# Attention and mixture-of-experts block: the order of the projection steps in a stage, and the place of the W load in the queue

### Which function is being tuned?

```python
# x: (2, 1024, 128); _layernorm without gain or bias
def attn(x):                                  # 16 heads of 64
    q, k, v = jnp.split(x @ W_qkv, 3, axis=-1)
    score = jnp.einsum('bihd,bjhd->bijh', q, k) / 64 ** 0.5
    wmat = jax.nn.softmax(causal(score), axis=2)
    return jnp.einsum('bijh,bjhd->bihd', wmat, v).reshape(b, l, 1024) @ W_out

x = x + _layernorm(attn(_layernorm(x)))
x = x + _layernorm(ffn(_layernorm(x)))        # top-1 of 8 experts, 128 -> 512 -> 128
```

### What does the change do?

In an even stage the list of steps has another order: `Q0` to `Q3` stand ahead of more of the maxima and scores than before. In the sync engine's list the load of the next `W` is issued at step `S9` instead of `S0`, which is behind `stack_k` of the same stage.

```diff
@@ step_order
-    even = "M0 M1 M2 Q0 M3 M4 Q1 M5 S0 C0 S1 Q2 M6 S2 M7 S3 Q3 M8 S4 S5 O0 S6 M9 S7 S8 M10 S9 M11 O1 B0 R0 S10 S11"
+    even = "M0 M1 Q0 M2 Q1 M3 S0 C0 Q2 M4 S1 M5 Q3 S2 M6 S3 M7 S4 M8 S5 O0 S6 M9 S7 S8 M10 S9 M11 O1 B0 R0 S10 S11"
     odd = "M0 M1 T0 T1 M2 M3 Y0 M4 V0 M5 S0 S1 M6 V1 S2 M7 S3 S4 O0 S5 M8 M9 C0 S6 M10 Y1 S7 S8 M11 O1 S9 R0 S10 B0 S11"
@@ body of the sync engine
                         b1 = (r // 2 + 1) % 2
-                        if r in (0, 2) and (kind, i) == ("S", 0) and name != "last":
+                        if r in (0, 2) and (kind, i) == ("S", 9) and name != "last":
 
                             b = r // 2
                             sp.wait_ge(full["V"], 4 * p + 2 * b + 2)
                             sp.dma_start(W[:, b], w_slice(p + 1)).then_inc(w_loaded[b], 16)
```

### What does the profiler show before the change?

How to read it: one execution, slowest core, us unless ns; L and a number is a source line. 1 busy time by engine, 2 the same in 40 slices (tenths; PEclk the granted TensorE clock), 3 DMA queues, 4 the chain that set the end, 5 groups by cost and what they waited for, 6 DMA issues and landing times. The chain is left out here.

```text
span 695.4 us, 17363 instructions
## 1 busy us (share of the span) xinstructions
PE 563.9 (81%) x5898; PEld 457.4 (66%) x5899; DVE 468.3 (67%) x1376; ACT 330.9 (48%) x725; POOL 382.3 (55%) x387
## 2 busy tenths in 40 slices
PE   1797989898998989999999989898999726029890
PEld 1445777777786877778786868777778715029780
DVE  7685868686868787777868687877876475104562
ACT  1443636454646556564646465565644324015550
POOL 8005657474767676555667676755559540531344
PEclk9778999999999999999999999999999965559996
DMA  4423223141404050513324050505120040563530
GB/s 113 91 61 88 64 65 82 40 93 37 100 18 106 20 117 0 125 27 91 67 59 102 16 125 1 117 1 124 36 73 3 25 123 2 217 175 120 178 122 13
DMA packets 36275, 52.83 MB, mean 76 GB/s; under 512 B 4193, under 2 KB 24196, under 8 KB 36241
## 3 DMA queue, kind: packets, MB, share of 16 engines
q1 hardware_dynamic: 34704, 49.21, 27.6%
q0 software_dynamic: 1536, 3.19, 1.3%
HBM read 12.66 MB, written 6.90 MB: 28 GB/s over the span
## 5 line engine op out<-in xcount | busy, mean ns | idle before, releaser
L348 POOL TENSOR_TENSOR probs_lo<-probs 128x1024 f16<-128x1024 f32 (+2 forms) x250 | 279.2, 1148 | 5.3
L529 ACT ACTIVATE probs<-banks 128x512 f32<-128x512 f32 (+3 forms) x384 | 171.4, 489 | 124.7 <-PE banks L605 120.6
L591 PE MATMUL banks<-K,T 128*128 128x512 f32 (+3 forms) x384 | 148.0, 424 | 31.5 <-DMA K<-K 28.7
L343 POOL TENSOR_SCALAR_AFFINE_SELECT probs<-probs 128x512 f32<-128x512 f32 x64 | 41.0, 641 | 210.9 <-ACT probs L529 210.9
L413 DVE CUSTOM_DVE_ANT_0 junk<-banks,mask_rows 128x512 bf16<-128x512 f32 (+3 forms) x256 | 119.9, 487 | 44.8 <-PE banks L591 42.3
L603 PE MATMUL banks<-T,K 128*128 128x512 f32 (+3 forms) x384 | 138.7, 369 | 0.8 <-ACT probs L529 0.5
L605 PE MATMUL banks<-T,K 128*128 128x512 f32 (+3 forms) x384 | 128.7, 346 | 0.0
L591 PEld LDWEIGHTS banks<-K,T 128*128 128x128 f32 x384 | 70.7, 197 | 78.8 <-DMA K<-K 22.3
L620 PE MATMUL banks<-v_hi,probs 128*128 128x65 bf16 x1152 | 113.1, 195 | 5.6 <-DVE probs_lo L486 3.4
L620 PEld LDWEIGHTS banks<-v_hi,probs 128*128 128x128 bf16 x1152 | 104.9, 98 | 14.9 <-issue 11.9
L622 PE MATMUL banks<-v_lo,probs 128*128 128x64 f16 x1152 | 112.5, 194 | 0.0
(11 more groups left out here) (133 smaller groups left out, 731.0 us busy)
## 6 DMA issues: line engine op xcount, KB each, us to landing
T<-q_lo SPq DMA_DIRECT2D x32, 256.0 KB, 3.8
T<-T SPq DMA_DIRECT2D x32, 256.0 KB, 4.9
K<-K SPq DMA_DIRECT2D x32, 256.0 KB, 4.4
w_now<-weights SPq DMA_DIRECT2D x24, 322.0 KB, 2.6
xs_rows<-blank SPq DMA_DIRECT2D x8, 390.0 KB, 2.8
W<-in_L_attn_W_qkv_dram SPq DMA_DIRECT2D x16, 192.0 KB, 4.3
weights<-in_L_ffn_W_dram SPq DMA_DIRECT2D x8, 256.0 KB, 2.7
aux<-xs_rows SPq DMA_DIRECT2D x1, 1584.0 KB, 8.1
```

The lines of the kernel that those rows point to most:

```text
L348: pool.tensor_tensor(probs_lo[:, s, part], probs[:, s, part], probs_hi[:, s, part], ALU.subtract).then_inc(s_plo, 1)
L529: act.activation(probs[:, s, OFF[j] + c:OFF[j] + c + w], ps_s[:, n % RING_S, 0:w], ACT.Exp, scale=SCALE).then_inc(s_exp, 1)
L591: pe.matmul(ps_m[:, n % RING_M, 0:w], T1[:, b, s, P * i:P * i + P], K1[:, b, s, c:c + w], start=True, stop=True).then_inc(full["M"], 1)
```

### What were the times without the change?

| | |
|---|---|
| time, median of 3 runs | 697.16 us (693.39 to 697.69) |
| span of the profiled execution (its own time is recorded as this span) | 695.4 us |
| TensorE busy (matmul / weight load) | 563.9 us (81%) / 457.4 us (66%) |
| VectorE, ScalarE, GpSimd busy | 468.3 us (67%), 330.9 us (48%), 382.3 us (55%) |
| maxima matmuls, L591, x384 | 148.0 us busy, 31.5 us idle before them, 28.7 us of it to the K copies |
| projection matmuls, L576, x128 | 71.7 us busy, 5.8 us idle before them |
| K copies, from issue to landing | 4.4 us (median of 32) |
| W load, from issue to landing | 4.3 us (median of 16) |

### Faster or slower?

The edit saved 2.9% of the run time.

The changed kernel took 675.7 us (median of 4 runs, 674.83 to 677.3), the kernel before 695.27 us beside it (693.35 to 697.69): a ratio of 0.9706, 95% interval 0.9678 to 0.9734. The profiled execution has a span of 675.6 us against 695.4 us.

What follows compares the result with a forecast made beforehand. The prediction took TensorE to set the pace where the change acts (81% of the span). K waits of 24.7 us less 6 us of even-stage cost gave about 19 us less: 679 us, range 668 to 694.

Steps and rivals of the forecast that it cites:

- The wait that goes: TensorE's wait for stacked K at an odd stage's first maximum: 24.7 us over 14 times, expected to go almost wholly.
- How K comes earlier: Even stage: two maxima fewer ahead (about 1 us) and W load no longer between (another 1 us); K issued 2 us earlier.
- The cost in the even stages: VectorE waits 0.3 to 0.5 us more for ScalarE's copy of the first projection, 4 to 7 us over 14 stages.
- strongest counter-case: TensorE stands at third and fourth projection for VectorE's banks; late maxima cost 2.3 us a pair, 705 us; slower over 1%: 0.08.

### Why was the prediction right?

The main cause of the shorter time: the stacked K copies land before the first maximum of an odd stage asks for them. TensorE's waits for them went from 27.2 us in 15 odd stages to 0.5 us. When the old order was kept and K's landing was brought forward by queueing 512 KB of Q copies behind it, the odd stages shrank from 16.2 to 14.4 us and the kernel to 662.8 us; when K was held until it landed 2 us later, the kernel took 742.06 us against 696.05 us.

- **The wait that goes (priced at 24.7 us in 14 odd stages, "almost wholly"): right.** The 15 odd stages together lost 26.7 us of it.
- **How K comes earlier (1 us from two maxima, 1 us from the W load, reckoned by issue times): right in the issue, wrong in what it was taken to bring.** K is indeed issued 2.0 us earlier in the even stage (9.55 us behind its start instead of 11.57 us, in most of the stages), but by the trace it lands only 1.2 us earlier (15.70 instead of 16.94 us), which is less than the wait of 1.52 us; the rest of that wait is gone because the even stage ends 0.69 us later. Holding the issue back by about 1 us changed neither landing nor time (696.18 against 696.6 us). K lands behind the Q copies and W, queued ahead of it. Moving W alone took 0.43 us off a wait of 1.52 us and brought 686.58 us; the order alone left some 0.15 us of the wait, 0.77 us went by earlier Q copies and 0.66 us merely because the even stage before it ends later, and it brought 681.01 us. Both together took 675.7 us, the parts overlap: where the new order stands, W's place shortens an odd stage by only 0.2 us more, about the rest of the wait. That is some 3 us of the 5.3 us between these two medians; the rest was not followed.
- **The cost in the even stages (4 to 7 us, from VectorE waiting 0.3 to 0.5 us more for the first projection's copy): mis-sized, 10.3 us measured,** 0.69 us in each of 15. VectorE's own extra wait was indeed 0.3 us (0.55 to 0.85 us). But TensorE, with fewer maxima and scores ahead of the third projection, stood 0.85 us at it until VectorE freed its bank, and 0.57 us more at the eighth maximum, whose bank VectorE now empties only behind its third subtraction. Over 60 to 500 us these waits went from 2.7 to 12.3 us and from 0.2 to 8.0 us; together that is more than the stages grew, and no run tells the two apart. The cost is the new order's: with the old order kept, the even stages kept their 15.50 us. TensorE standing at the projections until VectorE frees their banks is the mechanism that the prediction had kept for its strongest counter-case. It was real, a third of the gain in the odd stages and not more than all of it.
- **What the sum left out: the clock.** In three early odd stages of the kernel before, the K wait of 2.29 to 2.82 us was followed by a granted clock of 0.50, and those stages took 18.3 to 18.8 us instead of 16.2 us. With the wait gone the clock stayed at 1.00 there. Beyond their waits these three stages lost 4.3 us, which is most of the 4.4 us left over.

So -19 us was met by -19.8 us between the profiled spans: -26.7 (wait) - 4.4 (mostly clock) + 10.3 (even stages) + 1.0 (rest). The cost that was too low and the clock that was left out nearly cancelled, which was luck; 679 us against a measured 675.7 us is closer than the account behind it.

### What carries over to other kernels?

The copies of a burst on one queue landed here in the order of their issue, one behind the other, so count the bytes between the first copy of a burst and the one that is needed first, and put those that are needed later behind it; its time of issue says little. Here that alone, with the old list of steps, brought 662.8 us, more than the change did. Moving producers forward in a fixed list of steps can empty a wait simply by moving the waiting to an earlier place, so compare the lengths of both stages, not the wait. And price a wait on TensorE with the clock behind it: look whether the stages with the longest waits are longer than their wait explains.

### What did the hardware show that was not expected?

The granted clock fell to 0.50 behind K waits of 2.29 us (with W alone moved behind one of 2.12 us, and with K held behind those of about 3.5 us in every odd stage) and stayed at 1.00 behind waits of 1.52 us in otherwise equal stages; the same eight transposes took 1.91 and 1.04 us. Holding the issue of two 256 KB copies back by about 1 us shortened their time from issue to landing from 4.3 to 3.6 us, and the first maximum behind them did not start later. A 128x8 combine of the maxima on VectorE, 0.17 us in the odd stages, took 0.78 us (before) and 1.51 us (after) in the even ones, where it ended with a 128x1024 subtraction on GpSimd that had begun before it.
